# Routing and dispatch inside the attention stages, and a deeper pipeline of the first attention

### Which function is being tuned?

```python
q = query @ Wq.T
gate = sigmoid(query @ Wg.T + bg)
k, v = split(kv @ Wkv.T)
q, k = feature_map(q), feature_map(k)        # where(x > 0, x + 1, exp(x))
kv_summary = einsum('bhsd,bhse->bhde', k, v)
z = 1 / (einsum('bhld,bhd->bhl', q, k.sum(-2))[..., None] + EPS)
out = (einsum('bhld,bhde->bhle', q, kv_summary) * z) * gate @ Wo.T
# experts, in each layer
top_logits, top_idx = top_k(norm(x) @ w_gate, 2)
weights = softmax(top_logits)
y = sum over the two chosen experts e of weights[e] * ffn_e(norm(x))
```

### What does the change do?

- The slot lists of the experts no longer are packed. Each expert has a region of 2,048 rows of its own, so a slot needs only the count of the tiles before it. Both `slot_x` and `slot_y` grow from 4,992 to 17,408 rows of 1 KB. Both are zeroed, by ScalarE's queue, 2 MB in each step of the first attention, and 2 MB once; before, only `slot_x` was, by SyncE's queue at the start.
- `route` is gone. Its work stands in the attention loops, for groups of 4, 4, 4, 2, 1 and 1 tiles: `pick` after a group's last logits, `rank` and `settle` one tile later. `send` stores the rows of two tiles at a time (`SENDS`) within the loops; tile 15 is sent in the feed forward.
- The feed forward reads the row of each tile from the table `tile_row` with a register load, on SyncE before each load and on ScalarE before each store. The weights of the choices are worked out behind its step 3.
- The first attention has more buffers (two or three of most), and its step spans seven tiles: sums of i+1, read of i, projections of i+2, turn of i+3, output of i-1, turn of i-2, router of i-3. The second context tile is loaded ahead of the expert weights.
- Some constant rows of layers 2 and 3 are loaded with those layers.

```diff
+ROUTE = ((0, 4), (4, 4), (8, 4), (12, 2), (14, 1), (15, 1))
+SENDS = {4: (0, 1), 5: (2, 3), 8: (4, 5), 9: (6, 7), 12: (8, 9), 13: (10, 11), 14: (12, 13), 15: (14,)}
...
-        slot_x = nc.dram_tensor("slot_x", (SLOT_TILES * P, D), F32, kind="Internal").ap()
+        slot_x = nc.dram_tensor("slot_x", (SLOT_ROWS, D), F32, kind="Internal").ap()
...
@@ attention0, tensor @@
-                    def body(i, times, qkv, norm):
-                        if qkv:
-                            project(i + 1, times)
-                        project_out(i, times)
-                        if qkv:
-                            sum_state(i + 1, times)
-                        if norm:
-                            turn_in(i + 2, times)
-                        turn_out(i, times)
-                        if qkv:
-                            read_state(i + 1, times)
-                        route_out(i, times)
+                    def body(i):
+                        if there(i - 3):
+                            route_out(i - 3)
+                        if there(i + 1):
+                            sum_state(i + 1)
+                        if there(i):
+                            read_state(i)
+                        if there(i + 2):
+                            project(i + 2)
+                        if there(i + 3):
+                            turn_in(i + 3)
+                        if there(i - 1):
+                            project_out(i - 1)
+                        if there(i - 2):
+                            turn_out(i - 2)
...
@@ attention0, scalar @@
+                    def blank_slots(j):
+                        for slot in (slot_x, slot_y):
+                            act.dma_start(slot[0:E * REGION].rearrange("(e c p) d -> c p e d", e=E, p=P)[j],
+                                          zeros.unsqueeze(1).to_broadcast([P, E, D])).then_inc(zeros_out[j // 4].up(), 16)
...
+                        if there(i):
+                            blank_slots(i)
...
@@ attention0, vector @@
+                        if there(i + 4):
+                            enter(i + 4)
+                        if there(i - 3):
+                            take_logits(i - 3)
+                        if there(i + 1):
+                            mask(i + 1)
+                        if there(i):
+                            divide(i)
+                        if there(i + 2):
+                            low_of_q(i + 2)
...
+                            maps(i + 2)
+                        if there(i - 1):
+                            leave(i - 1)
+                            leave_apply(i - 1)
...
@@ every attention, vector: take_logits @@
+                        settle_before(dve, i, MISC)
                         nc.vector.tensor_copy(logits[:, i, :], ps[:, MISC, 0:E]).then_inc(tile_done.up(times), 1)
+                        pick_behind(dve, i)
...
-        def route(layer):
+        def pick(dve, k):
+            o, n = ROUTE[k]
+            dve.wait_ge(tile_done.sem, tile_done.at(o + n))
+            for t in range(n):
+                last = nc.vector.max(top[:, o + t, :], logits[:, o + t, :])
...
+        def rank(pe, k, bank):
+            o, n = ROUTE[k]
+            pe.wait_ge(chosen_made.sem, chosen_made.at(k + 1))
...
+        def settle(dve, k, bank):
...
+            nc.vector.tensor_copy(slots[:, :, o:o + n].rearrange("p a t -> p t a"), slot_f[:, 0:n]
+                                  ).then_inc(slots_made.up(), 1)
+        def send(pool, t, layer, kept=None):
+            if kept:
+                k = [k for k, (o, n) in enumerate(ROUTE) if o <= t < o + n][0]
+                pool.wait_ge(kept.sem, kept.at(t + 1))
+                pool.wait_ge(slots_made.sem, slots_made.at(k + 1))
+            if layer == 0 and t % 4 == 0:
+                pool.wait_ge(zeros_out[t // 4].sem, zeros_out[t // 4].at(8 if t < T - 4 else 10))
+            for a in range(TOP):
+                nc.gpsimd.indirect_dma_start(
+                    slot_x, bass.IndirectOffsetOnAxis(ap=slots[:, a, t:t + 1], axis=0), xn2[:, t, :], None
+                ).then_inc(scattered.up(), 16)
...
@@ feed_forward @@
-                        sp.dma_start(xs[c % 2], slot_x[bass.ds((2 * i + c) * P, P), :]).then_inc(slot_in[c % 2].sem, 16)
+                        at = sp.value_load(tile_row[0:1, c:c + 1], min_val=0, max_val=SLOT_ROWS - P)
+                        sp.dma_start(xs[c % 2], slot_x[bass.ds(at, P), :]).then_inc(slot_in[c % 2].sem, 16)
...
-                        act.dma_start(slot_y[bass.ds((2 * i + c) * P, P), :], y[c % 2]).then_inc(slot_out[c % 2].sem, 16)
+                        at = act.value_load(tile_row[0:1, c:c + 1], min_val=0, max_val=SLOT_ROWS - P)
+                        act.dma_start(slot_y[bass.ds(at, P), :], y[c % 2]).then_inc(slot_out[c % 2].sem, 16)
...
+                    if first:
+                        gaps(dve)
+                        if not shared:
+                            tile_tables(dve)
```

More of the change, by code:

```diff
@@ L110, in build @@
         tile_expert = sb("tile_expert", [1, SLOT_TILES], I32)
+        tile_row = sb("tile_row", [1, SLOT_TILES], I32)
+        top = sb("top", [P, T, E])
+        index8 = sb("index8", [P, 4, E], U32)
+        index = sb("index", [P, 4, TOP])
+        onehot = sb("onehot", [P, 4, TOP, E])
+        chosen = sb("chosen", [P, 4, E])
+        count = sb("count", [P, E])
+        grid = sb("grid", [P, 4, E])
+        ranked = sb("ranked", [P, 4, TOP, E])
+        slot_f = sb("slot_f", [P, 4, TOP])
         work = sb("work", [P, WORK])
@@ L288, in attention0 @@
             neg_bg = carve(2)
[L289 to L297, removed]
+            xn, xT = carve(2, D), carve(2, KC, P)
+            xo, xoT = carve(2, D), carve(KC, P)
+            cT = carve(2, KC, P)
+            low_q, low_k = carve(D), carve(D)
+            qT, e_gate = carve(3, KC, P), carve(3, KC, P)
+            k_map = carve(2, D)
+            v_ones = carve(2, KC, 2, P)
+            state = carve(2, 2, KC, 2 * P)
+            divisor, attn = carve(KC, P), carve(2, KC, P)
+            zeros = carve(D)
             X, Q, GATE, KV, STATE, ND, OUT = 0, 1, 2, 3, 4, 6, 7
@@ L301, in flat, with there, over_bodies @@
                 return t.rearrange("p k t -> p (k t)")
[L303 to L307, removed]
+            def there(j):
+                return 0 <= j < T
+            def over_bodies(body):
+                for i in range(-4, T + 3):
+                    body(i)
             with nc.Block() as block:
@@ new lines, in body @@
+                    def body(i):
+                        if there(i + 4):
+                            norm_pool(pool, i + 4, stats_in, norm_in)
+                        if there(i + 2):
+                            gate_plus_one(i + 2)
+                        if there(i - 1):
+                            norm_pool(pool, i - 1, stats_out, norm_out)
+                            save_norm(pool, i - 1, xo[:, (i - 1) % 2])
+                        for t in SENDS.get(i - 3, ()):
+                            send(pool, t, layer, saved)
@@ new lines, in leave @@
+                    def leave(j):
+                        dve.wait_ge(out_made.sem, out_made.at(j + 1))
+                        nc.vector.scalar_tensor_tensor(
+                            out=x[:, j, :], in0=ps[:, OUT, 0:D], scalar=gain[:, layer:layer + 1], in1=x[:, j, :],
+                            op0=ALU.mult, op1=ALU.add).then_inc(added.up(), 1)
+                        dve.wait_ge(added.sem, added.at(j + 1))
+                        norm_stats(dve, j, x[:, j, :], stats_out, norm_out, 1)
@@ new lines, in leave_apply, with take_logits @@
+                    def leave_apply(j):
+                        dve.wait_ge(saved.sem, saved.at(max(0, j - 1)))
+                        dve.wait_ge(turned.sem, turned.at(max(0, j - 1)))
+                        norm_apply(dve, j, x[:, j, :], xo[:, j % 2], stats_out, norm_out, 1)
+                    def take_logits(j):
+                        dve.wait_ge(logits_made.sem, logits_made.at(j + 1))
+                        settle_before(dve, j, OUT)
+                        nc.vector.tensor_copy(logits[:, j, :], ps[:, OUT, 0:E]).then_inc(tile_done.up(), 1)
+                        pick_behind(dve, j)
@@ L784, in half_step @@
                                 split(i + 3, 0)
+                        for t in SENDS.get(i - 2, ())[b:b + 1]:
+                            send(pool, t, layer, norm_out.done)
                     for g in range(-6, HALVES + 3):
@@ L1097, in half_step @@
                             leave(i - 1)
+                        if b == 0 and there(i - 2, T):
+                            pick_behind(dve, i - 2)
                         if b == 1 and there(i + 4, T):
@@ L1173, in body @@
                             save_norm(pool, LANES * g + u, xn[u], times)
+                        for u in lanes:
+                            for t in SENDS.get(LANES * g + u, ()):
+                                send(pool, t, layer, saved)
```

(133 more changed lines are left out.)

481 lines of the change are left out of this document (199 added, 282 removed).

### Where does the old version spend its time?

How to read it: one execution, slowest core, us unless ns; L and a number is a source line. 1 busy time by engine, 2 the same in 40 slices (tenths; PEclk the granted TensorE clock), 3 DMA queues, 4 the chain that set the end, 5 groups by cost and what they waited for, 6 DMA issues and landing times. The chain is left out here.

```text
span 2107.1 us, 26182 instructions
## 1 busy us (share of the span) xinstructions
PE 1478.7 (70%) x7785; PEld 995.4 (47%) x7785; DVE 957.7 (45%) x2563; ACT 519.4 (25%) x1304; POOL 541.8 (26%) x762
## 2 busy tenths in 40 slices
PE   2878841936788887339999443089588888869990
PEld 2666631723555554216666432056356555646650
DVE  1454550325676666301111277222277777643223
ACT  0111110412444444202222000023233333211330
POOL 0111115046565552240000344500111112032005
PEclk7777765966999999669999656589788888769995
DMA  7111112522222221221111510233500000011334
GB/s 274 38 50 38 38 35 97 146 66 89 90 90 90 88 91 56 74 82 46 45 46 38 170 30 20 72 88 91 164 18 21 18 24 21 3 48 43 88 88 130
DMA packets 118197, 149.83 MB, mean 71 GB/s; under 512 B 15696, under 2 KB 102704, under 8 KB 117808
## 3 DMA queue, kind: packets, MB, share of 16 engines
q1 hardware_dynamic: 81648, 93.60, 14.6%
q0 software_dynamic: 12288, 33.57, 5.0%
q10 hardware_dynamic: 24128, 20.98, 2.9%
HBM read 97.11 MB, written 50.99 MB: 70 GB/s over the span
## 5 line engine op out<-in xcount | busy, mean ns | idle before, releaser
L245 PE MATMUL ps<-ident,work 128*128 128x128 f32 x536 | 124.5, 321 | 339.4 <-DMA work<-slot_x 159.3
L1959 PE MATMUL ps<-ffn_w,work 128*128 (+1 forms) x908 | 337.7, 505 | 3.3 <-issue 2.3
L245 PEld LDWEIGHTS ps<-ident,work 128*128 128x128 f32 x536 | 66.2, 154 | 400.8 <-issue 251.8
L237 POOL TENSOR_TENSOR work<-work,half 128x1 f32<-128x1 f32 x144 | 79.6, 562 | 597.0 <-DVE work L226 531.7
L1978 PE MATMUL ps<-ffn_w,work 128*128 (+3 forms) x798 | 216.0, 390 | 0.2 <-ACT work L2012 0.2
L2066 DVE TENSOR_TENSOR work<-work,ps 128x176 f32<-128x176 f32 (+3 forms) x172 | 72.7, 423 | 309.4 <-ACT work L2005 309.4
L1959 PEld LDWEIGHTS ps<-ffn_w,work 128*128 128x128 f32 x908 | 163.4, 195 | 97.0 <-issue 67.5
L942 ACT ACTIVATE ffn_w<-ps 128x512 f32<-128x512 f32 x256 | 147.3, 598 | 173.2 <-PE ps L845 162.2
L2061 DVE COPY work<-ps 128x256 f32<-128x256 f32 x172 | 72.8, 423 | 256.7 <-PE ps L245 256.7
L1033 DVE TENSOR_REDUCE work<-ps 128x4 f32<-128x1024 f32 (+1 forms) x160 | 156.5, 996 | 62.3 <-PE ps L832 60.8
L2005 ACT ACTIVATE work<-ps 128x176 f32<-128x176 f32 (+3 forms) x172 | 66.4, 386 | 452.2 <-PE ps L1959 451.8
(11 more groups left out here) (232 smaller groups left out, 2426.0 us busy)
## 6 DMA issues: line engine op xcount, KB each, us to landing
work<-slot_x SPq DMA_DIRECT2D x156, 128.0 KB, 2.2
slot_y<-work ACTq DMA_DIRECT2D x156, 128.0 KB, 2.4
work<-qk_parts SPq DMA_DIRECT2D x128, 96.0 KB
ffn_w<-in_up SPq DMA_DIRECT2D x16, 512.0 KB, 3.7
ffn_w<-in_down SPq DMA_DIRECT2D x56, 128.0 KB, 3.4
qk_parts<-work SPq DMA_DIRECT2D x16, 384.0 KB, 3.0
ffn_w<-in_up SPq DMA_DIRECT2D x2, 2816.0 KB, 14.0
slot_x<-ffn_w SPq DMA_DIRECT2D x3, 1664.0 KB, 14.8
```

Source lines behind the costliest of these rows:

```text
L237: nc.gpsimd.tensor_tensor(stats["rstd"], stats["var"], half[:], ALU.pow).then_inc(norm.rstd.up(times), 1)
L245: mm = nc.tensor.transpose(ps[:, bank, at + k * P:at + (k + 1) * P], src[:, k * P:(k + 1) * P], ident[:])
L1959: mm = nc.tensor.matmul(ps[:, bank, 0:n], xT[u][:, k, :], w, start=(k == 0), stop=(k == KC - 1))
```

### How fast was the old version?

| what | value |
|---|---|
| time, median of 3 runs | 2104.13 us (2101.84 to 2107.25) |
| profiled execution, own time | 2108.96 us |
| its span | 2107.1 us |
| PE busy | 1478.7 us (70%) |
| DVE busy | 957.7 us (45%) |
| ACT busy | 519.4 us (25%) |
| POOL busy | 541.8 us (26%) |
| HBM written | 50.99 MB |
| 600 to 700 us (attention of layer 1): PE, DVE, POOL busy | 81.8, 68.6, 59.1 us |
| 1600 to 1700 us (attention of layer 3): PE, DVE, POOL busy | 87.1, 76.4, 17.9 us |

### What was predicted before the run?

The prediction saw layer 0's attention as a chain from engine to engine, and routing and stores exposed before the feed forwards. Its terms, -57 - 134 + 32 = -159 us, gave 1945 us, 8 in 10 between 1895 and 2000.

### What happened to the run time?

Change in run time: -5.5%.

The changed kernel takes 1989.34 us (median; 1983.52 to 1994.33), the kernel before 2103.91 us: a ratio of 0.9453, 95% interval [0.9424, 0.9482]. That is 115 us less; 159 us less were forecast, and the time lies in the upper part of the range.

A forecast was written before the change was run, and what follows sets the result against it.

The forecast's parts named there:

- The first attention's steps were a chain: Layer 0's attention: steps go from engine to engine, gaps hold the clock down; 16.2 to 12 us a step, 67 us.
- filling and draining: Layer 0's attention: filling and draining the longer pipeline costs 25 us.
- The exposed routing and stores: Between last logits and first expert tile: 45, 45 and 34 us go in layers 0 to 2, 10 in layer 3.
- Routing and stores inside busy attentions: In the attentions: VectorE and GpSimd get routing and stores where they already are busy, costing 20 us.
- The register loads: Layer 0's feed forward: register loads before each load and store may hold up its short steps, 12 us.
- The wait of 17.7 us for the context: Layer 0's attention: the wait for the second context tile mostly goes, 15 us.
- The zeroing of 36 MB: ScalarE's queue: 34 issues at 8.2 us each block it 279 us, time about 2224 us; slower than range: 0.03.
- -57: Layer 0's attention: net gain in us, from 67 for shorter steps and 15 for the wait, less 25.
- -134: Gaps from last logits to first expert tile, four layers: exposed routing and stores shrink by 134 us together.
- +32: Added costs in us: 20 for routing and stores inside attentions, 12 for register loads in layer 0's feed forward.

### Why was the prediction right, and which terms were off?

The main cause of the 115 us is the deeper pipeline of the first attention. With it alone in the kernel before, and routing, stores and list as they were, the time fell from 2102.5 to 2016.3 us, 86 us, three quarters of the gain. All else together brought the other 27 us, though it took 130 us out of the gaps between the attentions and the feed forwards; and some 17 of the 27 are a wait for context that went when the zeroing moved to ScalarE's queue (first logits at 64.9 us, not 81.6).

- *The first attention's steps were a chain, so a deeper pipeline would bring them from 16.2 to about 12 us, and its clock up; net 57 us with 25 us for filling and draining it.* The mechanism was right and the size too small. With the pipeline alone the steps are 9.4 us, VectorE's 31.2 and TensorE's 33.7 us of work filling a stretch of 37 us, at a granted clock of 1.00, that is 2.4 GHz all the time, where it was 0.71 before. First to last logits fell from 231.9 to 128.7 us. The Trainium skill, "TensorE: Matmul & The Clock Gate", Part 1, says that the clock has two states, 1.2 and 2.4 GHz, and that TensorE's activity releases the throttle; the trace agrees: the granted clock, a mean of the two levels at 0.71, went to 1.00 as the gaps closed. The order within the step is some part of this: with the projections put first again the steps are 10.1 us. The filling was charged too high: in the changed kernel the first logits come at 64.9 us, not 67.2, though a wait of 17.7 us went, so it cost some 15 us by estimate.

- *The exposed routing and stores shrink by 45, 45, 34 and 10 us.* Right: from the last logits to the first expert tile the four layers have 40, 46, 37 and 7 us less, 130 against the 134 forecast.

- *Routing and stores inside busy attentions cost 20 us.* This is the term that failed. They cost 61 us in layers 1 to 3 (in single profiles, which differ by up to 8 us a layer) and, by the steps, 32 us in the first attention. The forecast looked at VectorE and GpSimd, and left out TensorE: ranking a group of four tiles takes 8 matmuls of at most 32 columns, 16 instructions, 3.4 us on TensorE in layer 3, ahead of the next tile's router in its queue. Issued twice they cost 48 us more over the four attentions; with 10 of the 32 a layer taken away, 20 us come back. The Trainium skill, same page, "LDWEIGHTS (loading the stationary operand)", says that a weight load costs by its columns and not by its rows; the trace agrees in kind: at the full clock f32 loads of 128 columns took 0.19 us with 64 rows as with 128. For their length the measurement decides: an estimate by the formula of that page of the Trainium skill is 0.107 us for 128 columns, and each load of a ranking matmul took 0.19 to 0.34 us, mostly 0.33, at the lower clock.

- The rest of that term is the stores, the clock and VectorE. With the stores back behind the attentions of layers 1 to 3, 19 of the 61 us return. In layer 3 they cost by the clock: behind a wait of TensorE that was 0.4 us longer, the granted clock fell to 0.50 and eight matmul instructions took 3.69 us, not 1.95, so that the step took 24.2 us and not 21.0. In the first attention the step behind a ranking ran at 0.73, and three groups of its matmuls took 4.4 us longer than one step earlier; issuing the ranking twice cost 11 us there, against the 32, and the rest was not taken apart. In layer 2, VectorE's own routing instructions are on the path: there ranking (13 us) and stores (4 us) leave 13 of 30 us, and TensorE waits 2.3 us for VectorE where it waited 0.5. In layer 1 the two tests make 22 us where 12 were added, so that their sum of 56 for the three layers comes near the 61 in part by chance. What VectorE's instructions cost by themselves wasn't measured.

- *The register loads cost 12 us in layer 0's short feed-forward steps.* Right in place, a little small: that feed forward grew by 14.3 us, and without the register loads it is back at 79.6 us (79.4 before). The whole kernel is 21 us faster without them; by the stages, 14 us are in that feed forward and 6 in the other three, for which nothing was forecast.

- *The wait of 17.7 us for the context mostly goes.* It goes, but the early load of the second tile is not enough. With that load and the zeroing still on SyncE's queue, a wait of 15.2 us for the third tile remained; it went when ScalarE issued the zeroing.

- *The zeroing of 36 MB could block ScalarE for 279 us.* It didn't: most issues took 0.38 to 0.6 us, and a step of 9.4 us ran at the full clock beside a DMA share of 0.89. With 23% of the DMA engines busy, the step had the same length.

So -57 was -73, -134 was -130, and +32 (20 for the attentions, 12 for the register loads) was +83 (61 and, over all the feed forwards, 22), the first attention's own 32 us counted in its -73. Without those 32 us the pipeline gained about 105 us where 57 were forecast. That the time came out inside the range, 11 us from its upper end, is in part luck: the pipeline's surplus made up for some two thirds of what the routing and the stores cost beyond the forecast.

### What carries over to other kernels?

Work that is moved off an exposed gap is not free where it lands: list its instructions on every engine, with TensorE's tiny matmuls at a price taken from rows of the trace and not by their columns, and charge them in full wherever that engine's queue sets the step. Charge the clock too: here a short wait in a dense step was followed by matmuls at half the granted clock. A pipeline in which each group of an engine uses only results of an earlier step paid twice, by the waits that went and by the clock that the closed gaps gave. A register load ahead of each load and store lengthened steps of about 2 us by some 0.36 us each (14 us over 39 tiles), and longer steps by less.

### What did the runs show of the hardware?

- An instruction of a ranking matmul of f32 (two for each matmul) took 0.33 to 0.37 us in the mean with 8 columns and 0.34 to 0.35 us with 24 or 32; its weight load of 128 columns took 0.19 us at the full clock and 0.33 us at the lower.
- The same eight f32 matmul instructions of 512 columns took 1.95 us at a granted clock of 1.00 and 3.69 us at 0.50.
- Zeroing that kept the DMA engines 89% busy at 296 GB/s left a 9.4 us compute step as long as with 23% and 72 GB/s.
- On ScalarE, a store whose row comes from a register load issued 0.71 us behind the copy before it, and 0.03 us with a fixed row.
